# Attention and channel mix over 32 batches: the loop of two turns on the engines against turns that are all written out

## What was changed

The loop on the engines goes, and the Python loop writes out all 35 turns (-2 to 32) into each engine's stream. The turn number is then a Python integer everywhere: waits compare with constants, addresses in DRAM are constants, and `alone` and all its calls are taken out. The work, its order on each engine and the semaphores stay as they are.

```diff
-    def alone(eng):
-        eng.nop(nofuse=True)
...
-        def run(eng, turn):
-            for b in range(-2, 3):
-                turn(b, b % 2)
-            with eng.Fori(1, (BATCH - 4) // 2) as i:
-                turn(i * 2 + 1, 1)
-                turn(i * 2 + 2, 0)
-            for b in range(BATCH - 3, BATCH + 1):
+        def run(turn):
+            for b in range(-2, BATCH + 1):
                 turn(b, b % 2)
...
-                sp.dma_start(x_in[parity][:, :, :], x[bass.ds(p, 1), :, :].rearrange("b (t p) d -> p (b t) d", p=P)
+                sp.dma_start(x_in[parity][:, :, :], x[p:p + 1, :, :].rearrange("b (t p) d -> p (b t) d", p=P)
...
                 pool.wait_ge(exp_done, NS * b + j + 1)
-                alone(pool)
...
                     dve.wait_ge(max_filled[u], max_count(b, j) + 1)
-                    alone(dve)
...
                     pe.wait_ge(rows_ready, TILES * (p + 1))
-                    alone(pe)
...
                         pe.wait_ge(max_drained[u], count)
-                        alone(pe)
...
-            run(pe, turn)
+            run(turn)
```

More of the change, by code:

```diff
@@ L155, in has @@
     def has(batch):
-        return not isinstance(batch, int) or 0 <= batch < BATCH
+        return 0 <= batch < BATCH
     def early(batch, n):
-        return isinstance(batch, int) and batch < n
+        return batch < n
     def wait(eng, sem, value):
-        if not (isinstance(value, int) and value <= 0):
+        if not (value <= 0):
             eng.wait_ge(sem, value)
-    def alone(eng):
-        eng.nop(nofuse=True)
     ctx = ExitStack()
@@ L282, in stack @@
                     sp.wait_ge(score_filled, NS * (p - 1))
-                    alone(sp)
                 for kind, dst, src, terms, done in (("q", q_stack[parity], split_a, (0, 0, 1), q_stacked),
@@ L295, in turn @@
             def turn(b, parity):
-                if has(b + 2) and not (isinstance(b, int) and b == -2):
+                if has(b + 2) and not (b == -2):
                     sp.wait_ge(rows_ready, TILES * (b + 2))
-                    alone(sp)
                     if has(b):
                         sp.wait_ge(x_used, TILES * (b + 1))
-                        alone(sp)
                     load_x(b + 2, parity)
@@ L308, in turn @@
                         sp.wait_ge(drained["op", m], b)
-                        alone(sp)
-                    sp.dma_start(out[bass.ds(b - 1, 1), :, :].rearrange("b (t p) d -> p (b t) d", p=P),
+                    sp.dma_start(out[b - 1:b, :, :].rearrange("b (t p) d -> p (b t) d", p=P),
                                  total[:, :, :]).then_inc(stored, 16)
-            run(sp, turn)
+            run(turn)
             sp.wait_ge(stored, 16 * BATCH)
@@ L380, in turn @@
                     for kind, m, ahead in POOL_WORK.get(j, []):
-                        if has(b + ahead) and not (kind in ("rstd", "rows") and isinstance(b, int) and b == -2):
+                        if has(b + ahead) and not (kind in ("rstd", "rows") and b == -2):
                             work(kind, m, b + ahead, (parity + ahead) % 2)
@@ L400, in _ @@
             nc.gpsimd.memset(v_ones[1][:, :, :, :], 1.0).then_inc(v_cleared[1], 1)
-            run(pool, turn)
+            run(turn)
         @block.scalar
@@ L471, in turn @@
             def turn(b, parity):
-                if isinstance(b, int) and b == 0:
+                if b == 0:
                     act.wait_ge(weights_split, len(weight))
@@ L485, in _ @@
             act.wait_ge(x_cols_cleared, 1)
-            run(act, turn)
+            run(turn)
         @block.vector
@@ L574, in turn @@
                     for kind, m, ahead in DVE_WORK.get(j, []):
-                        if has(b + ahead) and not (kind in ("stats", "moments", "ln") and isinstance(b, int) and b == -2):
+                        if has(b + ahead) and not (kind in ("stats", "moments", "ln") and b == -2):
                             work(kind, m, b + ahead, (parity + ahead) % 2)
@@ L593, in _ @@
             dve.wait_ge(consts_ready, 6)
-            run(dve, turn)
+            run(turn)
         @block.tensor
@@ L697, in work @@
                 name_of = {"kf": "fk", "r": "fr", "wv": "fv", "op": "o"}.get(kind, kind)
-                if name_of in weight and isinstance(p, int) and p == 0:
+                if name_of in weight and p == 0:
                     pe.wait_ge(weights_split, list(weight).index(name_of) + 1)
```

## The program it belongs to

```python
def reference(x, q_proj, k_proj, v_proj, o_proj, W_r, W_k, W_v, mu_r, mu_k):
    xn = layernorm(x)                                  # over the 256 features, eps 1e-5
    # attention, 16 heads of 16 features, causal
    q, k, v = (einsum('hkd,bsd->bhsk', w.reshape(16, 16, 256), xn) for w in (q_proj, k_proj, v_proj))
    s = einsum('bhqk,bhsk->bhqs', q, k) / sqrt(16)
    p = softmax(where(tril, s, -inf))
    a = einsum('hdv,bhsv->bsd', o_w, einsum('bhqs,bhsk->bhqk', p, v))
    # channel mix
    prev = xn shifted by one token, zero at the start
    xr, xk = (m * xn + (1 - m) * prev for m in (mu_r, mu_k))
    f = sigmoid(xr @ W_r.T) * (square(relu(xk @ W_k.T)) @ W_v.T)
    return x + a + f
```

## Baseline

| what | value |
|---|---|
| time, median of 3 runs | 1881.73 us (1879.0 to 1887.54) |
| profiled execution: its time, its span | 1887.24 us, 1885.1 us |
| PE busy | 1736.9 us, 92%, 13568 instructions |
| DVE busy | 1405.6 us, 75% |
| ACT busy | 1125.1 us, 60% |
| POOL busy | 993.9 us, 53% |
| chain that ended last | PE 81%, DVE 7%, issue 5%, ACT 4% |
| instructions recorded | 45109 |
| queues that bring instructions | 136 packets, 2.23 MB, and 99 packets, 0.81 MB |
| mean granted TensorE clock | 0.975 of full speed |

### One profiled run, no edit

The page is one execution under the profiler, slowest core; times in us unless marked ns, Lnnn a source line. Parts: engine busy times, 40 slices in busy tenths (PEclk is TensorE's granted clock), DMA queues, the critical chain, the costliest instruction groups (busy, mean ns, idle before and its releaser), DMA issues.

```text
span 1885.1 us, 45109 instructions
## 1 busy us (share of the span) xinstructions
PE 1736.9 (92%) x13568; PEld 1132.6 (60%) x13568; DVE 1405.6 (75%) x5195; ACT 1125.1 (60%) x1608; POOL 993.9 (53%) x1518
## 2 busy tenths in 40 slices
PE   4899999999999999999999999999999998999986
PEld 3556666565665666666565665666666565666653
DVE  4777878777877777778777787777877677887762
ACT  3466666665665656666565666656656566666643
POOL 6356655555654546645555555556645455555521
PEclk9899999999999999999999999999999999999988
DMA  4331223332223332223331233331223331233300
GB/s 129 81 78 54 64 69 91 92 91 60 56 69 91 91 92 57 58 69 91 92 91 48 56 80 92 91 90 53 65 69 91 92 84 39 71 82 91 80 13 23
DMA packets 68395, 140.24 MB, mean 74 GB/s; under 512 B 7744, under 2 KB 42688, under 8 KB 68160
## 3 DMA queue, kind: packets, MB, share of 16 engines
q1 hardware_dynamic: 65856, 136.15, 28.0%
q10 hardware_dynamic: 2304, 1.05, 0.2%
HBM read 18.61 MB, written 16.78 MB: 19 GB/s over the span
## 4 chain that ended last, share of the span: by engine, by line
PE 81%; DVE 7%; issue 5%; ACT 4%; POOL 1%; DMA 1%; SPq 0%; DVEq 0%; ACTq 0%; POOLq 0%
PE bank L604 36%; PE attn L678 16%; PE top L638 13%; PE score L656 9%; ACT probs L469 4%; DVE top L565 4%; PE bank L722 3%; PE bank L704 2%; DVE maxes L565 1%; DVE split_a L495 1%; PE bank L740 1%; SPq L292 0%; DMA k_stack<-split_b 0%; DMA x_in<-x 0%; POOL k_stack L398 0%
## 5 line engine op out<-in xcount | busy, mean ns | idle before, releaser
L565 DVE CUSTOM_DVE_ANT_0 top<-top,causal 128x512 f32<-128x512 f32 (+3 forms) x2048 | 950.7, 521 | 428.8 <-PE top L638 425.5
L469 ACT ACTIVATE probs<-score 128x1024 f32<-128x1024 f32 x640 | 658.3, 1029 | 472.0 <-PE attn L678 327.5
L372 POOL TENSOR_SCALAR_AFFINE_SELECT probs<-probs 128x256 f32<-128x256 f32 (+1 forms) x896 | 416.1, 478 | 834.3 <-ACT probs L469 831.0
L638 PE MATMUL top<-k_stack,q_stack 63*128 63x512 f32 (+3 forms) x2048 | 371.2, 379 | 52.3 <-issue 32.0
L678 PE MATMUL attn<-probs,v_ones 128*17 128x512 f32 (+3 forms) x4096 | 359.5, 447 | 1.0 <-POOL probs L372 1.0
L638 PEld LDWEIGHTS top<-k_stack,q_stack 63*128 63x128 f32 x2048 | 190.3, 186 | 233.9 <-issue 119.4
L656 PE MATMUL score<-q_stack,k_stack 64*128 64x512 f32 (+3 forms) x2048 | 294.4, 332 | 26.9 <-ACT probs L469 25.6
L565 DVE DVE_READ_ACCUMULATOR2_ANT maxes<- 128x1 f32 x2048 | 290.0, 142 | 0.0
L656 PEld LDWEIGHTS score<-q_stack,k_stack 64*128 64x128 f32 x2048 | 183.3, 188 | 52.1 <-ACT probs L469 48.2
L678 PEld LDWEIGHTS attn<-probs,v_ones 128*17 128x17 f32 x4096 | 82.3, 97 | 141.5 <-issue 86.9
L604 PE MATMUL bank<-xs,w_q 128*128 128x512 f32 x384 | 109.7, 423 | 9.2 <-POOL xs L336 9.2
(11 more groups left out here) (77 smaller groups left out, 2052.2 us busy)
## 6 DMA issues: line engine op xcount, KB each, us to landing
q_stack<-split_a SPq DMA_DIRECT2D x192, 256.0 KB, 4.5
k_stack<-split_b SPq DMA_DIRECT2D x192, 256.0 KB, 6.0
x_in<-x SPq DMA_DIRECT2D x32, 512.0 KB, 3.7
out<-total SPq DMA_DIRECT2D x32, 512.0 KB, 2.9
q_stack<-shifts ACTq DMA_DIRECT2D x128, 8.0 KB
probs<-wq_t SPq DMA_DIRECT2D x1, 256.0 KB, 3.8
probs<-wk_t SPq DMA_DIRECT2D x1, 256.0 KB, 4.0
probs<-wv_t SPq DMA_DIRECT2D x1, 256.0 KB, 3.9
```

The costliest lines, as they stand in the source:

```text
L372: ins = nc.gpsimd.affine_select(out=view, in_=view, compare_op=ALU.is_ge, fill=0.0, base=0, pattern=[[0, view.shape[1]], [1, P]], channel_ ...
L469: nc.scalar.activation(probs[:, j % NPB, :, :], score[:, :, :], ACT.Exp).then_inc(exp_done, 1)
L565: ins = nc.vector.tensor_tensor_reduce(out=part, in0=part, in1=causal[:, SEQ - keys:SEQ], scale=1.0, scalar=LOWEST, op0=ALU.add, op1=ALU.m ...
L638: ins = nc.tensor.matmul(top[u][:, at:at + keys], qs[rows_of, at_pair, tile * P:(tile + 1) * P], ks[rows_of, at_pair, 0:keys], start=True, ...
```

## A guess before measuring

TensorE, busy 92% of the span, was taken to bound the steady state. From 1881.7 us, 34 us for the back edges and 2 us for the no-operations were taken off, giving about 1846 us, range 1836 to 1857 us.

## Timing with the edit

Run time went down by 2.8%.

The kernel with all turns written out takes 1832.09 us (median of 4 runs, 1827.29 to 1836.67) against 1884.63 us before (median of 4 runs by now): a ratio of 0.972, 95% interval 0.9676 to 0.9764. The profiled execution took 1834.64 us, its span is 1832.9 us.

A forecast was written before the change was run, and what follows sets the result against it.

The forecast's parts named there:

- the price of a back edge: At the engine loop's back edge: 2.6 to 3.0 us less per iteration, 32 to 36 us over 12 back edges.
- the iteration that I took: Loop iteration from 692.31 to 805.06 us, 112.75 us: one undisturbed turn of 54.89 us, one across the back edge of 57.86 us.
- The straight turn of 55.06 us: First turn after the loop, already straight code, 1710.25 to 1765.31 us; taken to show straight code runs at the loop body's pace.
- Twelve standstills of TensorE: TensorE's stalls at the loop's back edge: 32.0 us in 12 stalls, longest 2.9 us, one per back edge of thirteen iterations.
- The no-operations: Removed no-operations on the engines: claimed to count for little, 0 to 5 us in all, 2 us in the sum.
- The rival: Written-out streams arrive too late, each of 26 loop turns stalls: 41 us more, 1922 us; slower by over 0.5%: chance 0.02.

The follow-up runs named there:

- the run meant for it: 96 no-operations added on TensorE at 12 turn starts, to the all-straight kernel with only TensorE's no-operations left in; 1824.88 us, ratio 0.9691, inconclusive.

## Afterwards

### Why the prediction was right in direction and too small

I forecast 1846 us (1836 to 1857); 1832.09 us was measured. The gain came from where I looked: the back edges of the engines' loops are the main cause. With all turns written out and every no-operation left in, the kernel took 1837.6 us against 1888.3 us before on the same chip, 50.7 us; with the no-operations gone as well the ratio to the kernel before went from 0.9747 to 0.972 only.

**The step that failed is the price of a back edge.** I set it at 2.6 to 3.0 us, by one iteration of 112.75 us against two straight turns of 54.9 to 55.06 us. Measured on the traces it is 4.12 us: from the first turn behind a back edge (351.13 us) to the one behind the last (1600.42 us), 11 iterations average 113.57 us, and the straight turns of the kernel with its no-operations left in average 54.73 us (113.57 - 2 x 54.73). Of the 1.3 us that I missed on each of 12 back edges, 16 us in all:

- 0.82 us is the iteration that I took. It was one of the cheap ones. Behind 8 of 12 back edges TensorE's granted clock fell from 1.00 to 0.50, and those iterations took 1.5 us more than those where it stayed; the trace before showed it, and I read one place instead of the mean. With TensorE's turns straight and the loop on the other engines alone, the clock fell behind 12 of 12 waits of TensorE for VectorE, so it comes with TensorE's standing still and needs no branch in its own stream. That a standstill without any loop does it was not shown: the run meant for it did not hold TensorE.
- 0.5 us is the straight turn. A turn inside the loop without a back edge takes 54.9 us, and 54.9 us again with four turns in the body; fully straight code with the same no-operations takes 54.73 us. So turns in the loop are a little slower throughout. The straight turn of 55.06 us that I took beside it is no measure of straight code either: the same turn takes 54.70 us (1661.39 to 1716.09 us) in the kernel with all turns written out and the no-operations left in; why it was longer is open. What makes the loop's turns slower (waits on registers, say) was not tried apart.

Split by cause instead, the price that I gave is that of the standstill alone: an iteration without the lower clock takes 112.52 us, 2.7 us over two loop turns of 54.9 us. What I put at nothing is the lower clock, about 1.1 us on the average of all iterations, and the slower turns of the loop, 0.3 us in two turns.

**Twelve standstills of TensorE: the right count with half of the cause.** I read the cost as TensorE's own. With the loop on TensorE alone the kernel took 1866.2 us, 41.6 us more than with no loop at all (1824.61 us); with the loop on the four other engines alone it took 1896.75 us, no less than before. The costs don't add up: against its own turns without a back edge an iteration loses 3.6 us with the loop on TensorE alone, 3.9 us with it on the other four, 3.8 us with it on all five. VectorE's standstills of 2.1 us show as waits in the trace with TensorE's turns written out and not in that of before, which speaks for the engines' standing still at the same moment. To write out TensorE's turns alone gains nothing; to write out the other four engines' alone, without their no-operations, gave 22 us (1888.3 to 1866.2 us) of the 64 us that all five give with those no-operations gone (to 1824.61 us), and by estimate some 13 of the 22 us are the no-operations' (0.41 us in some 32 turns).

**The no-operations: 0 to 5 us, which "can only bring the engine's start forward", was wrong in its reason.** On the other engines they cost 0.41 us a turn (54.73 against 54.32 us). On TensorE leaving them out made the turn longer, 54.32 to 54.48 us. The sum, 0.25 us in each of some 32 turns, is about 8 us where I put 2. The medians show less, 5 us (ratios 0.9747 and 0.972), and their intervals overlap; at the same mean clock of 0.987 an execution takes 1829.53 us without them and 1837.29 or 1837.84 us with them, 8 us.

**The rival** that straight code arrives too late and stalls each turn did not happen: TensorE's standstills fell from 32.0 to 0.6 us, and the instruction queues brought less, 110 and 85 packets for 136 and 99 (the second because the no-operations went: with them left in, straight code brought 104).

In the profiled execution one loss lies against it. Behind the turn's start at 1709.46 us the kernel after needs 123.4 us to its end, that of before (from 1765.31 us) 119.8 us, with a clock of 0.50 in several stretches from 1761 us on; at the start it is 1.2 us behind (129.31 against 128.10 us). So the forecast 36 us, 16 more for the back edges, 6 more for the no-operations and 5 less at the two ends make 53 us, and the two spans differ by 52.2 us. The loss at the end does not come of straight code as such: with all turns written out and the no-operations left in, the same end takes 117.7 us. The four executions of the kernel after lie 9 us apart, with mean clocks of 0.982 to 0.988, and the profiled one has 0.983; so part of the loss may be this execution's own.

### What to carry to other kernels

Price a back edge by the mean over all iterations against straight turns, not by one clean place: what follows on the standstill (here a lower clock behind 8 of 12) belongs to it. Where engines loop in step their back edges overlap, so undo the loop on all of them or expect little; and a longer body can make each back edge dearer, here 4.12 us with two turns and 5.89 us with four, so that 5 of them in place of 12 gained 11.3 us only. Look at the waits of "issue" by engine and at the packets of the instruction queues in both traces before trusting a count of branches.

### What the runs showed of the hardware

- TensorE's loop brought more code than it executed. With two turns in its loop, queue q8 had 136 packets, with its turns written out and the same no-operations 111; it stood 2.2 to 2.9 us at each of the 12 back edges. Queue q14 shows nothing of the kind with two turns in the body: 99 packets with the loop, 104 with straight code. The Trainium skill ("Runtime: NRT & Kernel Launch", Instruction fetch mechanics) says that code is prefetched in sequence and that a taken branch to code outside the held blocks waits for a fetch. The 25 extra packets and the standstills agree with it.
- ScalarE stood at most 0.2 us on issue with two turns in the body and up to 5.2 us with four, with 41 packets more in queue q14 than in straight code. The Trainium skill ("Runtime: NRT & Kernel Launch", Instruction fetch mechanics) has a taken branch wait where its target is not among the code held; that this is so for ScalarE's longer body is not shown, since no run here shows how much an engine holds.
- With all turns written out and no-operations behind TensorE's waits alone the turn took 54.32 us, with none at all 54.48 us; the times of the two kernels aren't told apart. Without them TensorE waited 32 times for VectorE's `split_b` (11.3 us in all, and 10.5 us with the loop on the four other engines), with them once, 1.4 us. Why is open.
